# Moving two chains of byte sums from VectorE to GpSimd and the turns of the row maxima later

## The diff under test

The pieces of T2 and T4 are made by GpSimd, behind its T1 and T3 (T4's last five behind the loop of units), and no longer by VectorE. The turns of the maxima of groups 0 to 2 come after units a6, a11, a15 instead of a5, a9, a13; the turns into rows of groups 0 and 1 after b8, b12 instead of b6, b10, that of group 2 after product P2 of the first quad instead of after b14, and the turn of the maxima of group 3 after P6 instead of before it. `h_scale`, `max_out` and `row_out` move to match. In the first quad VectorE quantizes 2 + 2 pieces ahead of the combine of P7 and the rest behind it, instead of 2 + 6 ahead of it.

```diff
-for _t, _o in zip((4, 5, 5, 6, 7, 7, 8, 9, 9, 10, 11), range(KH // 2)):
+for _t, _o in zip((9, 9, 10, 10, 11, 11, 12, 12, 12, 13, 13), range(KH // 2)):
     T2_AT[_t].append(_o)
-for _t, _o in zip((12, 13, 13, 14, 15), range(5)):
+for _t, _o in zip((13, 14, 14, 14, 15, 15), range(6)):
     T4_AT[_t].append(_o)
@@ GpSimd
+        def t2_sum(o):
+            c = slice(o * 1024, (o + 1) * 1024)
+            if o == 0:
+                g.wait_ge(s_mm, UI[("b", NHB - 1, 3)] + 1)
+            g.wait_ge(s_t1, o + 1)
+            g.tensor_tensor(MT2[:, c], MB22[:, c], MT1[:, c], ALU.subtract, saturate=False
+                            ).then_inc(s_t2, 1)
+
+        def t4_sum(o):
+            c = slice(o * 1024, (o + 1) * 1024)
+            if o == 0:
+                g.wait_ge(s_mm, UI[("b", NHB - 1, 11)] + 1)
+            g.wait_ge(s_t2, o + 1)
+            g.tensor_tensor(MT4[:, c], MB21[:, c], MT2[:, c], ALU.subtract, saturate=False
+                            ).then_inc(s_t4, 1)
...
                 t_sums(T_AT[t])
+                for o in T2_AT[t]:
+                    t2_sum(o)
+                for o in T4_AT[t]:
+                    t4_sum(o)
...
+        for o in range(sum(len(x) for x in T4_AT), KH // 2):
+            t4_sum(o)
@@ TensorE
-            if kind == "a" and hb == NHB - 1 and t in (5, 9, 13):
+            if kind == "a" and hb == NHB - 1 and t in (6, 11, 15):
                 max_turn(t // 4 - 1)
-            if kind == "b" and hb == NHB - 1 and t in (6, 10, 14):
-                row_turn(t // 4 - 1)
+            if kind == "b" and hb == NHB - 1 and t in (8, 12):
+                row_turn(t // 4 - 2)
...
             if q == 0:
-                max_turn(3)
+                row_turn(2)
                 pe.wait_ge(s_t2, KH // 2)
...
             product(Y, A(q, 0, 0), MT2, first=False)
             if q == 0:
+                max_turn(3)
                 pe.wait_ge(s_t1, KH // 2)
@@ VectorE (its t2_sum and t4_sum, the same with v for g, are gone)
-                    if t in (5, 9, 13):
+                    if t in (6, 11, 15):
                         h_scale(t // 4 - 1)
-                    for o in T2_AT[t]:
-                        if o == 0:
-                            v.wait_ge(s_mm, UI[("b", NHB - 1, 3)] + 1)
-                        t2_sum(o)
-                    for o in T4_AT[t]:
-                        t4_sum(o)
...
-            if q == 0:
-                for o in t4[:2]:
-                    t4_sum(o)
             quants(2)
             combine(q, W_11, P2, ps[2], 0, W_E1)
             s_three(q)
             if q == 0:
                 h_scale(3)
-                for o in t4[2:]:
-                    t4_sum(o)
+                quants(2)
+            else:
+                quants(6)
+            combine(q, W_22, P7, ps[q % 2], 1, W_P5)
             quants(6)
-            combine(q, W_22, P7, ps[q % 2], 1, W_P5)
@@ ScalarE
-                if hb == NHB - 1 and t in (7, 11, 15):
-                    row_out(t // 4 - 1)
+                if hb == NHB - 1 and t in (9, 13):
+                    row_out(t // 4 - 2)
...
+            copy_out(q, P1, ps[q % 2], 0, 0)
             if q == 0:
+                row_out(2)
                 max_out(3)
-            copy_out(q, P1, ps[q % 2], 0, 0)
```

More of the change, by code:

```diff
@@ L1354, in _ @@
                 v.tensor_tensor(Cn(s), Bn(s), Cn(s), ALU.mult).then_inc(s_yp, 1)
-        t4 = [o for o in range(KH // 2) if not any(o in x for x in T4_AT)]
         for q in range(NQD):
```

## The program it belongs to

```python
x = feat_patch                                   # (8, 2048, 2048)
xn = layernorm(x)
s = ssm_branch(xn)                               # layer norm, 96 channels, conv, scan, out_proj + xn
h = silu(bitlinear(xn, w1)) * bitlinear(xn, w3)  # hidden 5632
g = silu(bitlinear(h, w2))
out = x + s * g
# bitlinear: rows quantized to int8 range by their max |.|; weights rounded to -1, 0, 1 by their mean |.|
```

## Where the time went without the edit

| what | value |
|---|---|
| time, median of 3 runs | 2076.39 us (2069.49 to 2084.51) |
| the profiled execution: time, span of its slowest core | 2072.63 us, 2071.1 us |
| spans of the 8 cores | 2040.8 to 2071.1 us |
| PE busy | 1968.9 us (95%) |
| DVE busy | 1454.6 us (70%) |
| ACT busy | 994.2 us (48%) |
| POOL busy | 470.3 us (23%) |
| granted TensorE clock, cores 0 to 3, 4 to 7 (medians) | 0.985, 0.972 |

### One profiled run, no edit

How to read it: one execution, slowest core, us unless ns; L and a number is a source line. 1 busy time by engine, 2 the same in 40 slices (tenths; PEclk the granted TensorE clock), 3 DMA queues, 4 the chain that set the end, 5 groups by cost and what they waited for, 6 DMA issues and landing times.

```text
span 2071.1 us, 28176 instructions; the slowest of 8 cores (2040.8 to 2071.1 us)
## 1 busy us (share of the span) xinstructions
PE 1968.9 (95%) x9244; PEld 955.1 (46%) x9358; DVE 1454.6 (70%) x1673; ACT 994.2 (48%) x988; POOL 470.3 (23%) x445
## 2 busy tenths in 40 slices
PE   3778999999999999999999999999999999999998
PEld 3776344444444444444444444444444444444443
DVE  6998224225899887766774666688987876787785
ACT  3987666564222225566664545552343433344351
POOL 0003001000233334333420776282011011111101
PEclk8887789999999999999999999999999999999999
DMA  9999989995899997899997898984475758857561
GB/s 305 335 339 325 305 261 314 319 317 208 253 290 290 277 288 238 270 289 306 298 305 253 280 340 269 324 283 146 153 249 180 249 189 265 280 189 246 186 218 61
DMA packets 155116, 543.26 MB, mean 262 GB/s; under 512 B 22364, under 2 KB 67420, under 8 KB 118908
## 3 DMA queue, kind: packets, MB, share of 16 engines
q1 hardware_dynamic: 57212, 371.92, 55.4%
q0 software_dynamic: 29152, 85.63, 13.5%
q10 hardware_dynamic: 68608, 83.91, 11.7%
HBM read 445.82 MB, written 95.55 MB: 261 GB/s over the span
## 4 chain that ended last, share of the span: by engine, by line
PE 61%; DMA 12%; DVE 11%; DVEq 6%; issue 5%; ACT 4%; SPq 1%; ACTq 1%; POOLq 0%
PE ps L883 33%; PE ps L933 25%; DVEq L1297 4%; DMA stg<-w2B 4%; DMA stg<-w1B 4%; DMA at<-a_scr 3%; PE ps L996 2%; DVE ps L1303 2%; DVE at L1348 2%; DVE at L1296 1%; ACT stg L1430 1%; DVE wq L1126 1%; DVEq L1346 1%; DVE stg L1157 1%; ACT stg L1434 1%
## 5 line engine op out<-in xcount | busy, mean ns | idle before, releaser
L883 PE MATMUL ps<-qx,wq 128*128 128x512 bf16 x5518 | 1231.8, 383 | 21.7 <-DVE at L1296 7.8
L883 PEld LDWEIGHTS ps<-qx,wq 128*128 128x128 fp8e4 x5632 | 554.1, 99 | 698.2 <-issue 77.5
L1434 ACT ACTIVATE stg<-stg,th 128x2048 int16<-128x2048 f32 x132 | 261.8, 1994 | 165.9 <-DVE ps L1305 49.5
L1552 ACT ACTIVATE at<-at,th 128x512 f32<-128x512 f32 x176 | 126.2, 717 | 321.1 <-DVE at L1281 317.1
L1296 DVE TENSOR_TENSOR at<-ps,at 128x512 f32<-128x512 f32 x176 | 120.9, 687 | 192.1 <-ACT at L1552 127.7
L1430 ACT ACTIVATE stg<-stg 128x2048 f32<-128x2048 f32 x117 | 222.9, 1909 | 50.2 <-DMA stg<-w2B 23.5
L933 PE MATMUL ps<-at,qx 128*128 128x512 fp8e4 x1056 | 235.8, 379 | 1.9 <-ACT qx L1450 1.9
L1281 DVE TENSOR_TENSOR at<-ps,at 128x512 f32<-128x512 f32 x128 | 87.9, 688 | 196.8 <-PE ps L883 125.3
L1157 DVE TENSOR_TENSOR stg<-stg,ev 128x1536 int16<-128x1536 f32 (+1 forms) x120 | 191.8, 1622 | 38.6 <-DMA stg<-h_scr 36.9
L933 PEld LDWEIGHTS ps<-at,qx 128*128 128x128 f16 x1056 | 103.2, 98 | 132.2 <-issue 11.5
L1126 DVE TENSOR_SCALAR wq<-stg 128x2048 fp8e4<-128x2048 int16 x88 | 125.8, 1430 | 8.8 <-ACT stg L1434 8.8
(11 more groups left out here) (172 smaller groups left out, 1974.8 us busy)
## 6 DMA issues: line engine op xcount, KB each, us to landing
stg<-w2B SPq DMA_DIRECT2D x88, 1024.0 KB, 11.5
stg<-w1B SPq DMA_DIRECT2D x84, 1024.0 KB, 13.6
stg<-w3B SPq DMA_DIRECT2D x81, 1024.0 KB, 11.4
stg<-h_scr SPq DMA_DIRECT2D x60, 768.0 KB, 6.1
h_scr<-at ACTq DMA_DIRECT2D x176, 256.0 KB, 9.7
stg<-h_scr SPq DMA_DIRECT2D x60, 640.0 KB, 5.7
at<-bc_scr POOLq DMA_DIRECT2D x64, 384.0 KB, 9.0
a_scr<-at ACTq DMA_DIRECT2D x72, 256.0 KB, 17.5
```

The costliest lines, as they stand in the source:

```text
L883: return pe.matmul(bank(u)[:], wq_s((m, hb))[:, j:j + 128], qx[:, o:o + 512], start=(c == 0), stop=(c == NCC - 1))
L1434: sc.activation(stgi(p), stg_s(p), AF.Copy, scale=wscale(PIECES[p][1])).then_inc(s_pc, 1)
L1552: sc.activation(gs(g), gs(g), AF.Silu, scale=winv("1")).then_inc(s_ea, 1)
```

## Timing with the edit

Slower: a run takes 0.62% more time than it did.

The changed kernel takes 2093.19 us (median of 21 runs) against 2079.82 us of the kernel before in the same series; the ratio is 1.0062, with a 95% interval of 1.0043 to 1.008. That is 12.9 us slower (0.0062 x 2079.8; 8.9 to 16.6 by the interval), where 6.5 us faster was forecast. Disturbed runs, in which part of the chip ran at a lower clock, are left out of every ratio and every time of a single run here, not of the medians.

The account below looks back on a forecast made before the run. TensorE was taken to bound the kernel, with only 8.2 us of gaps from 1400 us on. Terms -2.35, -3.27, -1.9 and +1 summed to -6.5 us; likeliest 2070 us, range 2061 to 2080.

Parts of the forecast that it names:

- four TensorE waits that end or change: Last block and first quad of w2 products: gaps of 2.35, 1.88, 0.66, 3.27 us, together 8.2; net -6.5 us.
- a rival: Whole last block: GpSimd's byte sums and VectorE stretch each other, TensorE waits, 2086 us; no chance of its own given.
- The step that GpSimd is in time: GpSimd's 22 more sums take 44 to 63 us, ending 1466 to 1485; T4 needed after 1504, T2 at about 1478.
- The waits of 2.35, 1.88, 0.66 and 3.27 us: First maxima turn -2.35, last cast of h -1.9, third group's differences +1, combine of P7 -3.27 us.
- the 0.66 us wait: Third product's differences: may stay or grow, as the third group's scale computation (about 2.7 us) precedes them; +1 us.

Follow-up runs that it names:

- turns alone: Changed kernel's turns, scale computations and first-quad order, with T2 and T4 back on VectorE in their old places, against the kernel before: ratio 0.9972 (0.9958 to 0.9985).

## Review

### Why the prediction was wrong

**The cause.** The kernel became 12.9 us slower (ratio 1.0062) because one VectorE instruction of the second scale computation, over 128x4 elements and 0.20 us long elsewhere, was held 27.15 us, on every core, and TensorE idled 26.4 us at the row turn behind it. It began to wait 0.5 us into GpSimd's issue of the four y loads, and GpSimd then ran 13 byte sums without a pause; the instruction ended with the last. Both are needed. With a wait of each sum for the one before, the same instruction took 3.65 us, and the kernel was faster than before (ratio 0.9976). With one pause, after the second of the 13 sums, it took 5.60 us and ended at the pause. With the loads moved behind the chain, and 22 sums in an unbroken row, it took 1.79 us. In another form, with two tensor inputs, it took 27.13 us.

**The step that failed** is the pricing of two engines beside each other. The forecast of 6.5 us less was a sum of four TensorE waits that end or change, and it had no term for what GpSimd's sums do to VectorE's scale computation; that term measured 26.4 us of TensorE time. It stood only in a rival, outside the range of 2061 to 2080 us: that the sums and VectorE's work stretch each other (a byte sum of VectorE of 1.2 us had taken 1.70), that VectorE is late all through the block, and that the time is 2086 us. The rival's side and size were near (9.6 us above the kernel before, 12.9 measured), its mechanism was not. The 1.70 us reads better as a wait than as a stretching: the instruction began at 1421.36, GpSimd's sum beside it ended at 1421.98, and the 1.08 us behind that are no more than the work of 1.2. A VectorE instruction of this kind waits for the sum's end, however short it is itself, so four instructions over 128x4 and four over 128x128 elements cost up to a whole sum each: in the kernel with the loads last, a scale computation of 2.7 us took 15.8 (1414.13 to 1429.95), and TensorE idled 11.4 us. And one that begins in an issue with sums right behind it is passed over at the ends of sums.

The Trainium skill, page "SBUF — State Buffer", section "Who interferes with whom", says that VectorE and GpSimd share a port pair as an exclusive lock, which a VectorE instruction needs if it has two inputs in SBUF beside a GpSimd instruction that reads SBUF, or if it runs in a 2-port performance mode, and that whichever comes second is blocked wholly until the first has finished. The traces agree where the wait began in a sum (1.79 to 1.90 us, up to the sum's end); where it began in the issue, the wait went past the ends of 13 sums, and there the measurement decides.

The trace of the kernel before held a small case of it, which I had not looked at. DVE and POOL, one timeline each, in an earlier block:

```profile
770.46 3.71 DVE L1126 TENSOR_SCALAR wq<-stg 128x2048 fp8e4<-128x2048 int16 x1
```

```profile
770.10 0.60 POOL L686 DMA_DIRECT2D at<-bc_scr  x1 [0.61 <-POOL ev L693]
770.72 2.35 POOL L726 TENSOR_TENSOR at<-at 96x1024 f32<-96x1024 f32 x1
```

A cast that takes 1.22 us alone began in GpSimd's issue, was not let in at the issue's end, waited for the one GpSimd instruction behind it (to 773.07) and took 3.71 us. The same is there on every core (3.71 or 3.72 us). In the changed kernel 13 instructions stood behind the issue.

**The step that GpSimd is in time** held: its last T2 sum ended at 1449.8 and its last T4 sum at 1471.4, before TensorE needed them. It was the wrong question; the chain's harm lay in what it kept from VectorE, and I had placed the scale computation against TensorE and not against GpSimd's list.

**The gains counted** are not shown to be the gains that came. The waits of 2.35, 1.88, 0.66 and 3.27 us, which the prediction took to end but for about 1 us, are all gone in the changed kernel, and so is one of 2.97 us in front of the first turn; but there TensorE stood still for 26.4 us ahead of the places of those four, in which the other engines could catch up. With the turns and the first quad's order changed and the sums left on VectorE, the 0.66 us wait did not end but grew to 2.71 us (the prediction had 1 us more for it), and a new one of 5.05 us stood at the second row turn. By gaps and slower matmuls that kernel loses 11.5 us of TensorE time in this stretch (5.05 + 2.71 + 0.34 us of gaps, 3.4 of slower matmuls and turns), against 12.2 in the kernel before, and yet it measures 5.7 us faster (ratio 0.9972, 0.9958 to 0.9985). That this is near the 6.5 forecast for the whole is luck as far as the traces show. The sums moved alone showed no gain (ratio 1.0063, 0.999 to 1.0135), with TensorE idle 10.8 and 4.6 us at two row turns.

**What stays open.** Why a wait that begins in the issue is passed over isn't shown, only that it is, in the changed kernel and three variants of it. In the same issues an instruction over 128x4 that began 0.14 us in took its usual 0.17 us; those held began 0.25, 0.5 and 0.66 us in. Also open is where some 5 us of the gain of the variants comes from, turns alone above all: the trace before was taken where that kernel took 2072.6 us, and these runs where it takes 2056.5, so the two can't be laid side by side.

### What to carry to other kernels

Before work moves to GpSimd, look at which VectorE instructions will run beside it and which of them TensorE waits for: each may cost the rest of one GpSimd instruction, whatever its own length. In a long row of GpSimd instructions, pauses keep a stall short; a wait of each on the one before was enough here (22.93 instead of 22.01 us for nine sums), and so was taking the issue of loads out of the row. The move of the sums brought nothing even so: with the pauses the ratio was 0.9976, and with the sums left on VectorE and only the turns and the order changed 0.9972. A short instruction drawn for many us without a semaphore is being held by something else; compare its end with the ends on GpSimd.

### What the runs showed of the hardware

- A VectorE instruction of the scale computation that begins while a GpSimd byte sum runs is let in at that sum's end (1.79, 1.88, 1.90 us for instructions of 0.2 us).
- Those that began 0.25, 0.5 and 0.66 us into GpSimd's issue of four loads, with byte sums right behind, were let in only when GpSimd paused: after 3.65, 5.43, 5.60, 5.89, 27.13 and 27.15 us. One that began 0.14 us into it was not held (0.17 us). A pause of 0.15 us (1423.94 to 1424.09) was enough.
- An issue with nothing right behind it held none for long: in the kernel before, the second of two quantizings, both done in 2.89 us, began at 1471.17 amid the issue of four x loads (1470.60 to 1472.76) and took its usual 1.49 us; casts that began amid an issue of writes to memory took 1.63 instead of 1.22 us.
- Not all VectorE instructions wait: beside the unbroken row, the reciprocal over 128x4 took 0.18 us as always, and the reduction from PSUM 0.68 us.
- A GpSimd byte sum over 128x1024 takes 1.96 us in a row (21.59 / 11), 1.6 times VectorE's 1.22 us.
